# Low halves of expert weights by way of a PSUM bank, and one bank fewer for the edge sums

## The diff under test

ScalarE now scales every piece twice: once into the float16 high part, as before, and once into a PSUM bank in float32. VectorE forms the low part from that bank less the high part, without scaling. The bank is taken from the edge sums, which keep five. ScalarE waits until the bank's last piece has been subtracted.

```diff
-        AGG = (0, 1, 3, 4, 5, 6)
+        AGG = (0, 1, 3, 4, 5)
         PICKS = (2, 7)
+        gained = bank[6]
...
-                e.activation(w1_hi[:, k, ee, hs], w1_stage[:, k, hs], ACT.Copy, scale=w1_gain[:, ee, k:k + 1]
+                e.activation(w1_hi[:, k, ee, hs], w1_stage[:, k, hs], ACT.Copy, scale=w1_gain[:, ee, k:k + 1])
+                if ee or step > HI_AT:
+                    e.wait_ge(w1_lo_made, PIECES * ee + step - HI_AT)
+                if ee:
+                    e.wait_ge(w2_lo_made, PIECES * ee)
+                e.activation(gained[:, 0:HALF], w1_stage[:, k, hs], ACT.Copy, scale=w1_gain[:, ee, k:k + 1]
                              ).then_inc(w1_hi_made, 1)
...
-            e.scalar_tensor_tensor(w1_lo[:, k, ee, hs], w1_stage[:, k, hs], w1_gain[:, ee, k:k + 1], w1_hi[:, k, ee, hs],
-                                   ALU.mult, ALU.subtract).then_inc(w1_lo_made, 1)
+            e.tensor_tensor(w1_lo[:, k, ee, hs], gained[:, 0:HALF], w1_hi[:, k, ee, hs], ALU.subtract
+                            ).then_inc(w1_lo_made, 1)
...
-                e.activation(w2_out[:, i % 2, 0, :], w2_stage[:, w2_piece(i)], ACT.Copy, scale=scale_of(SW2, ee)
+                e.activation(w2_out[:, i % 2, 0, :], w2_stage[:, w2_piece(i)], ACT.Copy, scale=scale_of(SW2, ee))
+                e.wait_ge(w1_lo_made, PIECES * (ee + 1))
+                if at:
+                    e.wait_ge(w2_lo_made, at)
+                e.activation(gained[:, 0:PIECE2], w2_stage[:, w2_piece(i)], ACT.Copy, scale=scale_of(SW2, ee)
                              ).then_inc(w2_hi_made, 1)
...
-            e.scalar_tensor_tensor(w2_out[:, i % 2, 1, :], w2_stage[:, w2_piece(i)], scale_of(SW2, ee),
-                                   w2_out[:, i % 2, 0, :], ALU.mult, ALU.subtract).then_inc(w2_lo_made, 1)
+            e.tensor_tensor(w2_out[:, i % 2, 1, :], gained[:, 0:PIECE2], w2_out[:, i % 2, 0, :], ALU.subtract
+                            ).then_inc(w2_lo_made, 1)
```

More of the change, by code:

```diff
@@ L842, in build_gnn_moe @@
         MEASURE_AT, TOP_AT, HI_AT = 2, 8, 8
+        assert PIECES < W2_AT - W1_AT and PIECES < W_STEPS - (W2_AT - W1_AT)
         W_AT = EB * 3 * PICK
```

## The program it belongs to

```python
xh = (x @ W).reshape(N, H, D)
e = leaky_relu(a_src[src] + a_dst[dst], 0.2)
e = exp(e - segment_max(e, dst)[dst])
alpha = e / segment_sum(e, dst)[dst]
out = segment_sum(xh[src] * alpha[:, :, None], dst).reshape(N, H * D) + bias
out = batch_norm(out) * gamma + beta + x                     # layer 1
h = gelu(einsum('end,edh->enh', xn * ln_g + ln_b, W1) + b1)  # layer 2, 8 experts
y = einsum('enh,ehd->end', h, W2) + b2                       # top 2 of 8, weighted sum
```

## The kernel as it stood

| what | value |
|---|---|
| median of three runs | 1971.06 us (1967.65 to 1971.78) |
| the profiled execution | 1971.25 us, its span 1969.5 us |
| edge stage, first gather to last addition | about 93 to 1226 us |
| GpSimd, gathers L1050, x880 | 845.1 us busy, mean 960 ns, median 946 ns |
| VectorE, additions L1068, x880 | 377.5 us busy, mean 429 ns |
| TensorE, sums L1143, x1760 matmuls | 645.3 us busy, mean 525 ns |
| ScalarE, high parts L944 and L994, 32 each | 22.6 us each, mean 706 ns |
| VectorE, low parts L950 and L1002, 32 each | 24.0 and 23.9 us, mean 750 and 747 ns |

### Profiler output for the unedited kernel

How to read it: one execution, slowest core, us unless ns; L and a number is a source line. 1 busy time by engine, 2 the same in 40 slices (tenths; PEclk the granted TensorE clock), 3 DMA queues, 4 the chain that set the end, 5 groups by cost and what they waited for, 6 DMA issues and landing times.

```text
span 1969.5 us, 32803 instructions
## 1 busy us (share of the span) xinstructions
PE 1507.1 (77%) x9094; PEld 1189.5 (60%) x9094; DVE 1438.4 (73%) x3110; ACT 1080.9 (55%) x2380; POOL 1221.9 (62%) x1151
## 2 busy tenths in 40 slices
PE   6747676676766777766676665644999999999997
PEld 5535454454544545545454443543899898989896
DVE  7777777877778777787777877898666666666664
ACT  5656666656666566666656663661443434343443
POOL 1277777777777777777777775101466565656553
PEclk9967877767787777778777778775999999999999
DMA  5554546455464454555545453288233333333322
GB/s 166 170 144 123 146 140 164 130 142 155 138 165 138 133 152 140 164 143 134 147 139 165 121 136 89 97 295 201 36 52 48 52 48 52 49 52 49 51 42 34
DMA packets 142715, 233.44 MB, mean 119 GB/s; under 512 B 31143, under 2 KB 107569, under 8 KB 141361
## 3 DMA queue, kind: packets, MB, share of 16 engines
q0 software_dynamic: 62848, 147.68, 31.4%
q1 hardware_dynamic: 69765, 81.13, 13.3%
q10 hardware_dynamic: 9932, 2.52, 0.8%
HBM read 188.94 MB, written 43.15 MB: 118 GB/s over the span
## 4 chain that ended last, share of the span: by engine, by line
PE 40%; POOL 26%; issue 12%; DVE 12%; DMA 7%; ACT 2%; DVEq 1%; POOLq 0%; SPq 0%; ACTq 0%
POOL gather_ring L1050 26%; PE bank L1907 14%; PE bank L1924 14%; PE bank L1143 6%; DMA gather_ring<-node_table,src_slot 2%; PE bank L927 2%; DVE acc L1068 2%; DVE gather_ring L1095 2%; DMA x_rows<-meta 2%; DMA w_stage<-in_L_ffn_W 1%; PE bank L1888 1%; PE bank L677 1%; ACT acc L1692 1%; PE bank L1121 1%; DVE acc L1314 1%
## 5 line engine op out<-in xcount | busy, mean ns | idle before, releaser
L1050 POOL DMA_INDIRECT gather_ring<-node_table,src_slot x880 | 845.1, 960 | 268.4 <-issue 260.2
L1143 PE MATMUL bank<-gather_ring,onehot 128*128 128x264 f32 x1760 | 645.3, 525 | 312.2 <-DVE acc L1068 309.8
L1143 PEld LDWEIGHTS bank<-gather_ring,onehot 128*128 128x128 f32 x1760 | 429.9, 260 | 476.6 <-DVE acc L1068 378.8
L1068 DVE TENSOR_TENSOR acc<-acc,bank 128x264 f32 x880 | 377.5, 429 | 169.0 <-DVE acc L1068 113.7
L1991 POOL DMA_INDIRECT out_rows<-y,token_idx x105 | 203.7, 1940 | 217.6 <-DMA out_rows<-y,token_idx 157.7
L1959 ACT ACTIVATE hid<-bank,cols 128x256 f32<-128x256 f32 (+1 forms) x448 | 210.3, 551 | 141.7 <-PE bank L1907 138.7
L1907 PE MATMUL bank<-xe,w_hi 128*128 128x256 f16 (+1 forms) x1792 | 284.6, 267 | 1.1 <-ACT hid L1959 0.5
L1924 PE MATMUL bank<-w,hid_hi 128*128 x1680 | 278.3, 273 | 0.0
L1164 ACT ACTIVATE onehot<-iota_free,neg_dst 128x128 f32<-128x128 f32 x880 | 267.3, 386 | 0.0
L1095 DVE TENSOR_TENSOR gather_ring<-gather_ring,bank 128x2048 f32<-128x2048 f32 x110 | 250.4, 2277 | 2.0 <-ACT bank L1181 2.0
L1181 ACT ACTIVATE bank<-zbuf 128x64 f32<-128x64 f32 x110 | 25.0, 228 | 402.4 <-DVE zbuf L1090 402.4
(11 more groups left out here) (284 smaller groups left out, 1766.0 us busy)
## 6 DMA issues: line engine op xcount, KB each, us to landing
w_stage<-in_L_ffn_W SPq DMA_DIRECT2D x16, 1024.0 KB, 6.5
gather_ring<-node_table,src_slot POOLq DMA_INDIRECT x880
dst_row<-dst_rows SPq DMA_DIRECT2D x110, 128.0 KB, 3.3
w_split<-w_out SPq DMA_DIRECT2D x32, 256.0 KB, 3.1
w<-w_split SPq DMA_DIRECT2D x8, 1024.0 KB, 12.5
node_table<-acc SPq DMA_DIRECT2D x24, 264.0 KB
xt<-in_x SPq DMA_DIRECT2D x24, 256.0 KB, 2.9
r_ring<-in_x SPq DMA_DIRECT2D x6, 896.0 KB, 10.5
```

The costliest lines, as they stand in the source:

```text
L1050: e.indirect_dma_start(out=gather_ring[:, b % GB, j, :], out_offset=None, in_=node_table, in_offset=bass.IndirectOffsetOnAxis(ap=src_slot[ ...
L1068: e.tensor_tensor(a, a, bank[AGG[s % len(AGG)]][:, 0:ROW].rearrange("p (a c) -> p a c", a=1), ALU.add).then_inc(added, 1)
L1143: e.matmul(bank[AGG[s % len(AGG)]][:, 0:ROW], onehot[:, b % OHB, j, :], gather_ring[:, b % GB, j, :], start=True, stop=True).then_inc(summ ...
```

## Measured

New time over old: 0.9955, so close to no change.

The changed kernel takes 1962.17 us (median of 8 runs, 1959.12 to 1962.92), the kernel before 1970.86 us (8 runs, 1967.65 to 1972.06). The ratio is 0.9955, 95% interval 0.9944 to 0.9966: 8.7 us faster. The profiled execution of the changed kernel took 1960.09 us, its span is 1958.2 us, 11.3 us under the span of before.

The account below looks back on a forecast made before the run. The prediction took GpSimd's row of gathers in the edge stage to set the pace. Its terms summed as 1971 - 1 + 0 = 1970 us, between 1965 and 1976 us.

Parts of the forecast that it names:

- what is taken from VectorE reaches the end only where it starves or blocks the row of gathers: Edge stage: work taken from or given to engines other than GpSimd counts only if it starves or blocks the gathers.
- the 4 us that it took off VectorE: VectorE's 64 subtractions, 745 to about 683 ns each: 4 us saved, 0.5 us on the path through the eight last pieces.
- fewer stretched gathers: GpSimd's gathers, mean 960 against median 946 ns: up to 12 us in all, giving 1965 us; faster side 0.26.
- That GpSimd sets the pace: Edge stage: gathers of 0.95 us issued 0.30 us apart, waiting for a released ring buffer only 3.0 us in 750 us.
- That five banks do as well as six: TensorE's edge sums run five ahead, not six; three of a batch's eight wait for an addition, mostly hidden.
- That ScalarE has room: ScalarE's second scaling of 64 pieces adds 45 us, laid into its 264.8 us wait for VectorE; off the path.
- That the subtraction takes 683 ns: VectorE's low-part subtraction falls from a median of 745 ns to about 683 ns, as read from PSUM in the feed-forward stage.
- The fear that late sums push back TensorE's bias products: Once per expert, at low clock, a third sum delays bias products 0.6 us; gathers wait, 1976 us; slower side 0.26.

## Afterwards

### Why the prediction was wrong

**The cause of the 8.7 us.** GpSimd's gathers set the pace of the edge stage, and 38 of them were held up by the VectorE instruction that made the low parts of the weights, because it read two inputs from SBUF. They exceeded the median of 946 ns by 10.8 us in sum. With one input in PSUM none is held up by it, and the gathers' busy time fell from 845.1 to 834.3 us. That it is the place of the input was shown from both sides. With the short plain subtraction kept, but both inputs in SBUF, the kernel took 1972.43 us; with the long scaling instruction of before, but one input in PSUM, it took 1964.0 us; the kernel before took 1971.27 us beside them. The clock of TensorE was not the cause: with five banks alone its mean granted clock rose to 0.84 to 0.85 of full speed, from 0.81 to 0.83 before, as in the changed kernel, and the time stayed at 1971.0 us. What held the gathers up is what the Trainium skill states in "SBUF — State Buffer", section "Who interferes with whom": a VectorE instruction with two SBUF inputs contends with a GpSimd instruction that reads SBUF, and one with at most one SBUF input, outside the two-port modes, does not. The traces here agree: beside the low parts 135 gathers went over 1.0 us in the four kernels whose low part has two SBUF inputs, and none in the two kernels where it has one.

**The step that failed.** The prediction held that what is taken from VectorE reaches the end only where it starves or blocks the row of gathers, and of the 4 us that it took off VectorE it let the end see 0.5 us: eight low parts, one per expert, that release the next load of weights. It counted VectorE's time and its waits, and missed that an instruction of VectorE can lengthen one on GpSimd while neither waits for the other by a semaphore. It did see the trace of it, a mean gather of 960 ns against a median of 946 ns, "up to 12 us in all", and named fewer stretched gathers as the way to 1965 us. But it gave the excess no cause, put the term at nothing in its sum, and priced even the favourable case at 6 of the 12 us without a reason. The excess over 946 ns was 12.6 us (845.1 us less 880 times 946 ns), and the change removed 10.8 us of it. The measured 1962.17 us lies below the range, which ended at 1965.

**What held.** That GpSimd sets the pace: its waits for a released buffer of the gather ring stayed small, 5.2 us over the whole edge stage before and 8.7 us after, while TensorE's wait for additions grew by 34 us without any loss. That five banks do as well as six: with that part alone the kernel took 1971.0 against 1971.27 us. That ScalarE has room: its busy time rose from 1080.9 to 1120.0 us (the added copies took 671 ns each, forecast 706), and with that copy made but not used the kernel took 1972.66 us, no measurable difference. That the subtraction takes 683 ns was exact. The fear that late sums push back TensorE's bias products, and so the gathers, 1976 us, did not come true in the time. Its first half has some sign in the traces: in three of the eight experts the bias products now follow a sum without a gap, before in one. But the gathers did not feel it, as their idle time stayed at 268.3 us.

**Sizes.** The gathers' busy time fell by 10.8 us and the span of the profiled executions by 11.3 us, the medians by 8.7 us. The remainder is of the size by which executions of one kernel differ (1959.12 to 1962.92 us for the changed one), and it is not settled further. In the profiles of three of the four other kernels that were run (five banks alone, the low part from SBUF again, the scaling instruction from PSUM) the median gather itself was 949 ns, not 946, which over 880 gathers is 2.6 us: such a shift between executions is as large as the remainder. What the 4 us that VectorE saved are worth by themselves is not resolved either: 1962.17 us with the short subtraction, 1964.0 us with the long instruction from PSUM.

### What to carry to other kernels

Where one engine's row of like instructions sets the pace, compare the mean of one with its median: a gap means that some are stretched. Look in the timeline at what the other engines do beside the stretched ones, even where no wait connects them. If GpSimd's gathers are that row, check which VectorE instructions beside them read two operands from SBUF. Moving one operand to PSUM can pay even where VectorE gains almost nothing and another engine has to do 43 us of added work, as long as that engine has slack.

### What the runs showed of the hardware

- A held-up gather ends a fixed time after the VectorE instruction that held it: 0.81 to 0.83 us in all 135 cases beside low parts, for gathers that began from 0.03 to 0.56 us after its start, with lengths from 1.01 to 1.48 us. A gather that began 0.68 us or later after it took its usual 0.94 to 0.95 us.
- Three gathers at the start of the stage, beside other VectorE instructions with two SBUF inputs (128x392 and 128x784), end 0.82 us after them as well, the longest with 1.71 us. They are there in every kernel, so the changed kernel still has held-up gathers.
- It works the other way too, by less. When a gather started just before the point at which it would be caught, VectorE's instruction was lengthened: of the kernel before, the low part that began at 510.91 took 0.81 us beside a gather that began 0.08 us later and took 0.94 us. The longest low part of W1 by the scaling instruction was 806 ns with two inputs in SBUF and 745 ns with one in PSUM; by the plain subtraction 750 and 685 ns.
- The scaling instruction with its factor takes 743 to 747 ns (medians) for 128x512 and the plain subtraction 683 to 685 ns, whether or not one input lies in PSUM. The Trainium skill says in "SBUF — State Buffer", in the same section, that by inference a plain two-input instruction takes only the read interface and leaves the making of DMA descriptors (which say what a transfer moves) alone; the gathers here were stretched by it all the same, to 1.47 us. A gather of 0.95 us that still takes 0.82 us after the hold is held within its first 0.13 us. A read of the indices from SBUF by GpSimd would fit that, but no run here isolated which step of a gather is held up.
- Instructions of 0.22 us with two SBUF inputs (the four of the edge scores) stretched no gather over 1.0 us, but they do hold gathers too: in the kernel before, 12 gathers of 0.96 to 1.00 us that began 0.05 to 0.09 us after one of them ended 0.81 to 0.82 us after it.
